# Moving the threshold floors and the score clamps of a product-key attention from GpSimd to VectorE

## The edit

The two floor operations (AM scaled by -DELTA, FLOOR from the largest sum) and the two clamps of the centred scores leave GpSimd's stream and enter VectorE's. The floors come right behind sums_drop at VectorE's step 1, ahead of the next mask; the clamps come at its step 5, behind the mask and ahead of step 6 (they were at GpSimd's step 4). The semaphore floor_step goes; the floors count on top_step instead, which grows by two an item. Shapes and arithmetic are the same.

```diff
--- before.py
+++ after.py
@@ -778,7 +778,7 @@
 
         NDC = NCH // 2
         WINDOW = (0, 2, 3, 1)
-        STEPS = 6 + 6 + 6 + 1 + 3 + 3 + 3
+        STEPS = 6 + 6 + 6 + 1 + 3 + 3 + 2 + 3
         SPLIT = (1, 3)
         SPLITS = [d for d in range(NDC) if d % 4 in SPLIT]
         NSPLIT = len(SPLITS)
@@ -838,8 +838,8 @@
         s_load, s_wo, s_out, passed = sem("s_load"), sem("s_wo"), sem("s_out"), sem("passed")
         cast_done, zeroed, wf_mm, wf_ready, y_mm0, y_ready0 = (
             sem("cast_done"), sem("zeroed"), sem("wf_mm"), sem("wf_ready"), sem("y_mm0"), sem("y_ready0"))
-        xs_ready, sim_mm, sim_ready, top_step, cand_step, mx_ready, floor_step, thr_step, rel_ready, ecs_ready, z_step, z_done, rz_z, gain_ready = (
-            sem("xs_ready"), sem("sim_mm"), sem("sim_ready"), sem("top_step"), sem("cand_step"), sem("mx_ready"), sem("floor_step"), sem("thr_step"), sem("rel_ready"),
+        xs_ready, sim_mm, sim_ready, top_step, cand_step, mx_ready, thr_step, rel_ready, ecs_ready, z_step, z_done, rz_z, gain_ready = (
+            sem("xs_ready"), sem("sim_mm"), sem("sim_ready"), sem("top_step"), sem("cand_step"), sem("mx_ready"), sem("thr_step"), sem("rel_ready"),
             sem("ecs_ready"), sem("z_step"), sem("z_done"), sem("rz_z"), sem("gain_ready"))
         a_ready, clamped, low_step, high_ready, x_even, x_odd = (
             sem("a_ready"), sem("clamped"), sem("low_step"), sem("high_ready"), sem("x_even"), sem("x_odd"))
@@ -1276,12 +1276,6 @@
                     G.tensor_tensor(aS[:, :, a:4:2, :], sS[:, :, a, :].rearrange("p t (u j) -> p t u j", u=2),
                                     o.to_broadcast([128, NT, 2, 32]), ALU.subtract).then_inc(a_ready, 1)
 
-                def clamp_scores(n):
-                    wait_alone(pool, a_ready, n * 2 + 2)
-                    G.tensor_scalar(aS[:, :, 4, :], aS[:, :, 0, :], -NEG, FAR, ALU.min, ALU.max).then_inc(clamped, 1)
-                    wait_alone(pool, clamped, n * 2 + 1)
-                    G.tensor_scalar(aS[:, :, 0:4, :], aS[:, :, 0:4, :], -NEG, FAR, ALU.min, ALU.max).then_inc(clamped, 1)
-
                 def candidates(n):
 
                     pool.wait_ge(top_step, n * STEPS + 18)
@@ -1300,11 +1294,6 @@
                     pool.wait_ge(top_step, n * STEPS + 22)
                     G.tensor_tensor(ecs[:, :, :], cand[:, :, :], fin[:, :, 0:1].to_broadcast([128, NT, NCAND]), ALU.subtract).then_inc(rel_ready, 1)
 
-                def floors(n):
-                    wait_alone(pool, top_step, n * STEPS + 22)
-                    G.tensor_scalar(small[:, AM, :], small[:, AM, :], -DELTA, None, ALU.mult).then_inc(floor_step, 1)
-                    G.tensor_scalar(small[:, FLOOR, :], fin[:, :, 0], -80.0, None, ALU.add).then_inc(floor_step, 1)
-
                 def offsets(n):
                     pool.wait_ge(mx_ready, n + 1)
                     G.tensor_tensor(off[:, :], small[:, MX, :], top[:, :, 1, 0], ALU.subtract).then_inc(thr_step, 1)
@@ -1342,11 +1331,9 @@
                 pool.wait_ge(zeroed, 10)
                 candidates(0)
                 centre(0, 1, top[:, :, 1, 0, None, None])
-                floors(0)
                 relative_sums(0)
                 offsets(0)
                 centre_first(0)
-                clamp_scores(0)
                 low_part(0)
                 chosen_weights(0)
                 token_gain(0, 0)
@@ -1366,7 +1353,6 @@
                             if d == 1:
                                 centre_second(i + 1)
                             if d == 2:
-                                floors(i + 1)
                                 relative_sums(i + 1)
                             if d == 6:
                                 low_part(i + 1)
@@ -1375,7 +1361,6 @@
                             if d == 4:
                                 offsets(i + 1)
                                 centre_first(i + 1)
-                                clamp_scores(i + 1)
                             if (d + LEAD - 2) % NDC in SPLITS:
                                 if d + LEAD - 2 < NDC:
                                     weights_low(i, d + LEAD - 2)
@@ -1415,7 +1400,7 @@
 
                 def sums_max(n, second):
                     if second:
-                        wait_alone(dve, top_step, n * STEPS + 25)
+                        wait_alone(dve, top_step, n * STEPS + 27)
                     else:
                         wait_alone(dve, cand_step, n * 2 + 2)
                     for t in range(NT):
@@ -1427,14 +1412,23 @@
                     for t in range(NT):
                         V.match_replace(rc[:, t, :], fin[:, t, 0:8], cand[:, t, :], NEG).then_inc(top_step, 1)
 
+                def floors(n):
+                    V.tensor_scalar(small[:, AM, :], small[:, AM, :], -DELTA, None, ALU.mult).then_inc(top_step, 1)
+                    V.tensor_scalar(small[:, FLOOR, :], fin[:, :, 0], -80.0, None, ALU.add).then_inc(top_step, 1)
+
                 def threshold(n):
 
                     dve.wait_ge(top_step, n * STEPS + STEPS)
-                    dve.wait_ge(floor_step, n * 2 + 2)
                     for t in range(NT):
                         o = V.tensor_scalar(small[:, MX, t:t + 1], fin[:, t, 15:16], small[:, AM, t:t + 1], small[:, FLOOR, t:t + 1],
                                             ALU.add, ALU.max)
                     o.then_inc(mx_ready, 1)
+
+                def clamp_scores(n):
+                    dve.wait_ge(a_ready, n * 2 + 2)
+                    V.tensor_scalar(aS[:, :, 4, :], aS[:, :, 0, :], -NEG, FAR, ALU.min, ALU.max).then_inc(clamped, 1)
+                    dve.wait_ge(clamped, n * 2 + 1)
+                    V.tensor_scalar(aS[:, :, 0:4, :], aS[:, :, 0:4, :], -NEG, FAR, ALU.min, ALU.max).then_inc(clamped, 1)
 
                 def softmax_sum(n):
                     dve.wait_ge(z_step, n * 2 + 2)
@@ -1518,9 +1512,11 @@
                 halves(0)
                 sums_max(0, False)
                 sums_drop(0)
+                floors(0)
                 sums_max(0, True)
                 threshold(0)
                 chosen(0)
+                clamp_scores(0)
                 softmax_sum(0)
                 for d in range(LEAD - 1):
                     weights(0, d)
@@ -1550,12 +1546,15 @@
                                 sums_max(i + 1, False)
                             if d == 1:
                                 sums_drop(i + 1)
+                                floors(i + 1)
                             if d == 2:
                                 sums_max(i + 1, True)
                             if d == 3:
                                 threshold(i + 1)
                             if d == 4:
                                 scale_sums(i, nj)
+                            if d == 5:
+                                clamp_scores(i + 1)
                             if d == 6:
                                 if par == 0:
                                     copy_second_queries(g)
```

## The program it belongs to

```python
def _pk(x, Wq_pk, pk_keys):               # 8 heads, 64 x 64 keys, top 16
    b, n, _ = x.shape
    q = (x @ Wq_pk).reshape(b, n, P, HEADS, DIM_KEY).transpose(2, 0, 1, 3, 4)
    sim = jnp.einsum('pbnhd,pkhd->pbnhk', q, pk_keys)
    scores, idx = jax.lax.top_k(sim, PK_TOPK)
    idx0 = idx[0]
    idx1 = idx[1] * NUM_KEYS
    index = (idx0[..., :, None] + idx1[..., None, :]).reshape(b, n, HEADS, PK_TOPK * PK_TOPK)
    score = (scores[0][..., :, None] + scores[1][..., None, :]).reshape(b, n, HEADS, PK_TOPK * PK_TOPK)
    final_scores, pk_idx = jax.lax.top_k(score, FINAL_TOPK)
    final_indices = jnp.take_along_axis(index, pk_idx, axis=-1)
    final_scores = jax.nn.softmax(final_scores, axis=-1)
    return (final_scores, final_indices)
...
q = (x @ Wq).reshape(b, n, HEADS, DIM) * DIM ** (-0.5)
kv_scores, indices = _pk(x, Wq_pk, pk_keys)
ind = indices + (jnp.arange(HEADS) * NUM_KV)[None, None, :, None]
k = jnp.einsum('bnhk,bnhkd->bnhd', kv_scores, keys_table[ind])
v = jnp.einsum('bnhk,bnhkd->bnhd', kv_scores, values_table[ind])
sim = jnp.einsum('bihd,bjhd->bhij', q, k)
attn = jax.nn.softmax(jnp.where(causal, sim, neg), axis=-1)
out = jnp.einsum('bhij,bjhd->bhid', attn, v)
return out.transpose(0, 2, 1, 3).reshape(b, n, HEADS * DIM) @ Wo
```

## Where the time went without the edit

| | before |
|---|---|
| time, median of 3 (lowest to highest) | 2033.69 us (2032.76 to 2034.97) |
| the profiled execution's own time | 2033.69 us |
| its span | 2031.9 us |
| TensorE matmuls (PE) | 1927.7 us busy, 95% |
| VectorE (DVE) | 1638.6 us, 81% |
| ScalarE (ACT) | 1475.7 us, 73% |
| GpSimd (POOL) | 1340.6 us, 66% |
| granted TensorE clock, mean | 0.978 of full speed |
| chain that ended last | PE 81%, issue 3%, POOL 1%, DVE 1% |

### Its profile

The page is one execution under the profiler, slowest core; times in us unless marked ns, Lnnn a source line. Parts: engine busy times, 40 slices in busy tenths (PEclk is TensorE's granted clock), DMA queues, the critical chain, the costliest instruction groups (busy, mean ns, idle before and its releaser), DMA issues.

```text
span 2031.9 us, 43914 instructions
## 1 busy us (share of the span) xinstructions
PE 1927.7 (95%) x11396; PEld 1514.1 (75%) x11396; DVE 1638.6 (81%) x4903; ACT 1475.7 (73%) x3083; POOL 1340.6 (66%) x1560
## 2 busy tenths in 40 slices
PE   5996749999999999999999999999999999999997
PEld 3984437777777777777777777777777777777776
DVE  3563658888888888888888888888888888888886
ACT  3663237777877777877787777777777777777775
POOL 2440117777777777777777777777777777777775
PEclk9998869999999999999999999999999999999999
DMA  3000030000100020001000100001000100010001
GB/s 99 1 0 0 0 105 21 18 17 17 58 20 19 19 62 20 19 17 59 19 17 19 62 20 19 19 19 62 17 17 17 59 20 19 19 62 20 18 17 28
DMA packets 118154, 58.06 MB, mean 29 GB/s; under 512 B 109712, under 2 KB 116048, under 8 KB 116813
## 3 DMA queue, kind: packets, MB, share of 16 engines
q1 hardware_dynamic: 115298, 56.75, 10.3%
q10 hardware_dynamic: 2795, 0.70, 0.2%
HBM read 24.55 MB, written 0.70 MB: 12 GB/s over the span
## 4 chain that ended last, share of the span: by engine, by line
PE 81%; issue 3%; POOL 1%; DVE 1%; ACT 0%; DMA 0%; SPq 0%; DVEq 0%; POOLq 0%; ACTq 0%
PE ps L989 28%; PE ps L997 15%; PE ps L980 14%; PE ps L1001 8%; PE ps L1039 4%; PE ps L1057 3%; PE ps L974 2%; PE ps L1049 2%; PE ps L1024 2%; PE ps L1011 1%; PE ps L1017 1%; POOL k_W_low L1334 1%; PE ps L1040 0%; SPq L932 0%; DVE k_W L1448 0%
## 5 line engine op out<-in xcount | busy, mean ns | idle before, releaser
L1448 DVE SCALAR_TENSOR_TENSOR k_W<-ps,k_W 128x688 f32<-128x688 f32 x1028 | 892.3, 868 | 236.1 <-ACT k_W L1160 208.8
L1334 POOL TENSOR_TENSOR k_W_low<-k_W,k_W_high 128x688 fp32r<-128x688 f32 x513 | 851.3, 1660 | 334.7 <-ACT k_W_high L1165 334.7
L1160 ACT ACTIVATE k_W<-ps 128x688 f32<-128x688 f32 x1029 | 765.6, 744 | 376.4 <-PE ps L980 358.9
L989 PE MATMUL ps<-k_W,k_tab 128*128 128x344 f32 x2048 | 676.6, 453 | 0.0
L980 PE MATMUL ps<-k_X,k_sel 128*128 128x344 f16 x2058 | 472.6, 311 | 24.9 <-DMA k_X<-k_spl 13.7
L989 PEld LDWEIGHTS ps<-k_W,k_tab 128*128 128x128 f32 x2048 | 366.4, 190 | 127.3 <-issue 0.5
L1165 ACT ACTIVATE k_W_high<-k_W 128x688 fp32r<-128x688 f32 x513 | 395.6, 771 | 0.0
L997 PE MATMUL ps<-k_W_high,k_tab_high 128*128 128x344 f32 x1024 | 386.0, 379 | 0.0
L997 PE MATMUL ps<-k_W_high,k_tab_low 128*128 128x344 f32 x1024 | 325.0, 320 | 0.0
L980 PEld LDWEIGHTS ps<-k_X,k_sel 128*128 128x128 f16 x2058 | 176.4, 99 | 195.9 <-issue 91.5
L1001 PE MATMUL ps<-k_W_low,k_tab_high 128*128 128x344 f32 x1024 | 244.3, 320 | 0.0
(11 more groups left out here) (223 smaller groups left out, 2503.2 us busy)
## 6 DMA issues: line engine op xcount, KB each, us to landing
k_tab<-in_tables SPq DMA_DIRECT2D x9, 2048.0 KB, 7.2
k_X<-k_spl SPq DMA_TRANSPOSE x390, 2.4
k_xs<-x2T SPq DMA_DIRECT2D x33, 172.0 KB, 2.1
k_qT<-k_qs SPq DMA_DIRECT2D x33, 86.0 KB, 2.0
cst<-in_consts SPq DMA_DIRECT2D x1, 1024.0 KB, 19.3
wts<-in_weights SPq DMA_DIRECT2D x1, 896.0 KB, 13.4
cst<-in_consts SPq DMA_DIRECT2D x1, 874.5 KB, 17.1
xr<-in_xrows SPq DMA_DIRECT2D x1, 750.0 KB
```

The source lines that it names most:

```text
L989: mm = mm_(sums, tab[:, slot, at + k, :], W[:, d % RING, k, :], start=(d == 0 and k == 0), stop=(d == NDC - 1 and k == 1))
L1160: A(W[:, d % RING, :, :], ps[:, 2 * (d % 2):2 * (d % 2) + 2, 0:LOUT], ACT.Exp).then_inc(e_done, 1)
L1334: G.tensor_tensor(W_low[:, q % SPLIT_RING, :, :], W[:, d % RING, :, :], W_high[:, q % SPLIT_RING, :, :].bitcast(F32), ALU.subtract).then_i ...
L1448: V.scalar_tensor_tensor(W[:, d % RING, :, :], ps[:, 2 * (d % 2):2 * (d % 2) + 2, 0:LOUT], 0.0, W[:, d % RING, :, :], ALU.is_ge, ALU.mult) ...
```

## A guess before measuring

The prediction took TensorE to bound the kernel, with VectorE's masks ahead of steps 3 and 4 having least room. About 0.55 us plus 0.2 us, taken as 0.7 us x 64 items = 45 us, gave 2078 us (range 2040 to 2112).

## Timing with the edit

New time over old: 1.0069, so slower.

The kernel after takes 2048.5 us (median of 13 runs; 2034.7 us for the kernel before beside it): a ratio of 1.0069, 95% interval 1.0049 to 1.0090, so 14 us slower. The two profiled executions differ by 13.0 us of span, 2044.9 against 2031.9 us, at the same mean granted clock of 0.978.

What follows compares the result with a forecast made beforehand.

Steps and rivals of the forecast that it cites:

- TensorE bounds the loop, so what GpSimd sheds buys nothing: Where the change acts: TensorE busy 95% of the span, chain of waits 81% TensorE; GpSimd's shed operations are off the path.
- A short VectorE TENSOR_SCALAR on SBUF is held until a running GpSimd operation ends: Floors ahead of step 3's mask: held by the W_low subtraction until 1003.68, matmul due at 1004.42 about 0.55 us late.
- strongest way to the other side: At the floors: a 3-element, odd, partly strided operation doesn't wait for GpSimd, fits into 0.49 us; time stays 2034 us.
- The clamps are held too, but have room: Behind step 5's mask: the clamps collide with GpSimd as well, but masks there have 1.5 us and more of room.
- The size of the loss: At steps 3 and 4: about 0.55 us plus 0.2 us, taken as 0.7 us x 64 items = 45 us.
- The chances: Whole kernel: faster 0.03, same 0.13, slower 0.84.
- from GpSimd's end to the start of the mask: Ahead of step 3: subtraction lasts until 1003.68, then the mask starts near 1004.0.
- From the mask's end to its matmul: At step 3: mask ends near 1004.85, so its log-weight matmul starts near 1005.0.
- The next mask: Ahead of step 4, behind its MAX8 group: 1.1 us late against a step 0.55 us late, another 0.2 us lost.
- a queued GpSimd operation might go ahead of VectorE: At the floors: GpSimd's next operations, already queued, go ahead of VectorE; loss up to 1.5 us an item.

## Looking back

### Why the prediction had the right mechanism and three times the size

TensorE may start a step of an item only when VectorE has finished a certain mask; the masks ahead of steps 3 and 4 have the least room, and the two moved floors (128x3 operations) stand right ahead of the one for step 3. The times of day below are those of one item in the profiles of the kernel before (1002 to 1006 us) and of the changed one (1007 to 1017 us).

**TensorE bounds the loop, so what GpSimd sheds buys nothing: right.** GpSimd's busy time fell from 1340.6 to 1266.2 us. With the two clamps alone moved to VectorE the kernel took 2036.2 us, ratio 1.0006 (0.9978 to 1.0035): no gain.

**A short VectorE TENSOR_SCALAR on SBUF is held until a running GpSimd operation ends: right, and this is the main cause of the measured 14 us.** The prediction read it from a 4-element operation that takes 0.17 us as a rule, but 0.68 us and up to GpSimd's end when it met one. In the changed kernel the first floor took 0.88 us in nearly every item, up to 0.03 us behind the end of GpSimd's W_low subtraction (a 1.65 us operation), and pushed back the mask behind it, which TensorE then waited for. With the floors alone on VectorE the kernel took 2048.8 us. With each floor made of three 128x1 operations, which are not held (143 ns each), the kernel took 2034.1 us, ratio 0.9971 (0.9948 to 0.9995), though VectorE had four more instructions an item. With the same instructions in another order, the floors ahead of the three replaces, it took 2093.7 us. The prediction's strongest way to the other side was that a 3-element operation would not be held, being odd and partly strided. It fell for the first floor, which is contiguous. The strided one was never caught behind the subtraction, since the first waited in front of it; whether it would be held alone is open.

**The clamps are held too, but have room: right.** The first clamp took 1.39 us in the changed kernel, up to 1014.42, and the mask behind it still ended at 1015.66 for a matmul at 1016.57. Without the floors' move these clamps cost nothing that was measured (2036.2 us). Part of the hold was not new either. The three threshold compares behind it had been held before (1.35 and 1.80 us for the three, with one of up to 1442 ns); with the clamps in front, they meet an idle GpSimd and take 0.62 us.

**The size of the loss: wrong. This is the step that failed.** The sum said 0.55 us at step 3 and 0.2 us at step 4, 0.7 us x 64 = 45 us, and so 2078 us; measured were 0.19 and 0.03 us, 14 us and 2048.5 us. That this lies inside the range, 8.5 us above its low end of 2040 us, is owed to the range's width and to no term of the sum. The chances leaned on the sum too: slower had 0.84 and same 0.13, and with 2% as the line between them a loss of 0.7% is same. Three small terms had been rounded up, in a difference that was itself small:

- The largest: from GpSimd's end to the start of the mask: taken as about 0.32 us (1003.68 to 1004.0), measured 0.01 us (1008.44 to 1008.45). The first floor finishes 0.03 us behind the subtraction's end, and the second floor and the mask follow 0.07 us apart, overlapping the end of the one in front.
- From the mask's end to its matmul: taken as 0.15 us, measured 0.06 us (1009.31 to 1009.37).
- The next mask: taken as 1.1 us late, so that step 4 loses 0.2 us more. It was 0.67 us late (1.99 us behind the step 2 matmul, 1007.74 to 1009.73, against 1.32, 1002.98 to 1004.30). Mask to mask is 1.28 us and matmul to matmul was 1.24 us to begin with, so only 0.03 us was lost.

With these measured terms, which the prediction did not have, the rows of the kernel before give the result: the subtraction ends at 1003.68, the mask 0.87 us later at 1004.55, the matmul at 1004.61 instead of 1004.42. That is 0.19 us. The slip was to add an operation's whole duration where its neighbours start before it ends. The kernel before already showed such an overlap, of 0.08 us: a mask that starts at 1002.82 and takes 0.86 us, and the MAX8 group behind it at 1003.60.

That a queued GpSimd operation might go ahead of VectorE, up to 1.5 us an item, did not happen: the second floor ran in 0.15 us and the next GpSimd operation in 0.51 us, as before.

The Trainium skill, "SBUF — State Buffer", section "SBUF: two separate sides", describes the shared port pair as a lock that whichever starts first keeps for its whole instruction, with the other fully blocked. The rows agree: the held operations that began behind a GpSimd one all ended just behind its end, those of 3 and 4 elements by 0.02 to 0.03 us and the clamp of 96 elements by about 0.08 us, and GpSimd's subtraction kept its 1.65 us. The Trainium skill, "Advanced Engine Details and Errata", section "2x-2p Requirements", asks for the two-port mode that an odd outermost dimension be over 1 and equal on both sides; the 128x3 floor that was held and the 128x1 ones that were not agree with it.

### What to carry to other kernels

Before moving a small operation between VectorE and GpSimd, look up what the other engine runs at that moment: its duration on an idle neighbour (0.15 us here) says little if it can be held for the rest of a 1.65 us operation. What counts is the room of the next instruction that TensorE waits for: an operation held to 1.6 us behind step 5's mask was free, one held to 0.9 us ahead of step 3's mask cost 0.2 us an item, and moving the three replaces, which are not held, from ahead of the held operation to behind it cost 0.7 us more. When a loss is the small difference of a delay and a slack, take every term from starts in the timeline, not from durations added up.

### What the runs showed that was not expected

- A VectorE TENSOR_TENSOR with both inputs in SBUF is held like a TENSOR_SCALAR: with the floors in that form, the first took 890 ns at the median for 128x3, and the whole kernel 2049.6 us.
- TENSOR_SCALAR operations on 128x1 are not held (141 to 148 ns in all 192 looked at), so three of them beat one on 128x3 beside a busy GpSimd (2034.1 against 2048.5 us for the kernel).
- A hold can move: with the clamps on VectorE, the compares behind them went from 578 to 262 ns on average, which gives back 0.73 us or more an item.
- A stall of 0.2 us hardly appears as TensorE's idle time, since the records of neighbouring matmuls overlapped by 0.17 us at that place. It shows as 12 us more of TensorE busy time for the same matmuls, and in the waits of the weight loads (17.1 to 66.1 us).
